# Long convolutions with Toeplitz matrices of 64 rows instead of 128, in products of 64 rows by 32 columns

## The diff under test

The Toeplitz matrices have 64 rows, and the padding ahead of each filter shrinks from 128 to 64. The groups are worked in pairs: the even group's products use the rows 0 to 63 of the array, the odd group's the rows 64 to 127. The time is cut in four blocks of 64 steps, so a group has four products per channel, of 256, 192, 128 and 64 columns. Of the four blocks of v, two already lie in g in the partitions that their product needs, and their weights are read from g directly, with its stride; the other two are copied across the partitions into vg. ScalarE makes these copies, and GpSimd has no part in the block any more. One DMA per pair loads 128 rows of 1216 contiguous elements, into six buffers. VectorE's gating is one operation per group in place of two.

```diff
@@ -1313,7 +1313,7 @@
 H_ORDER = 2
 H_EMB, H_FILT = 33, 64
-PAD = P
+PAD = P // 2
 SIN_FREQ = 10.0
 TWO_PI = (6.28125, 0.0019350051879882812, 3.0199159819567e-07)
@@ -1334,26 +1334,29 @@
     nc, B = core.nc, core.B
     assert B == 32
-    GR, RING, HELD = C // 4, 4, 7
+    GR, RING, HELD = C // 4, 4, 6
+    GP, V_RING, BLK_T, ROW = GR // 2, 3, P // 2, PAD + L
     groups = range(H_ORDER * GR)
+    group_pairs = range(H_ORDER * GP)
     with ExitStack() as ctx:
         sb, sem, pair = core.stage(ctx, "hyena")
         g = sb("g", [P, 2, B, 3 * C])
         ps = core.psum
-        toep = sb("toep", [P, HELD, 4, L])
+        toep = sb("toep", [P, HELD, 3 * ROW + L])
         stats_ok, late_ok = sem("stats_ok"), sem("late_ok")
         early, late = Chain(sem("early"), 0), Chain(sem("late"), 0)
         normed, xT_ps, xT_sb, p_ps, centred, tapped, y_ps, g_sb = (
             sem(n) for n in ("normed", "xT_ps", "xT_sb", "p_ps", "centred", "tapped", "y_ps", "g_sb"))
         toep_in = [sem(f"toep_in{r}") for r in range(HELD)]
-        v_in, conv_ps, conv_sb, turned, gated = (sem(n) for n in ("v_in", "conv_ps", "conv_sb", "turned", "gated"))
-        def load_toeplitz(sp, n):
-            base = filters[n // GR, 0, PAD - P + 1:PAD]
-            at, r = base.offset + 4 * (n % GR) * (PAD + L), n % HELD
-            sp.dma_start(toep[:, r], bass.AP(filters.tensor, at, [[1, P], [PAD + L, 4], [1, L]])).then_inc(toep_in[r], 16)
+        moved, conv_ps, conv_sb, turned, gated = (sem(n) for n in ("moved", "conv_ps", "conv_sb", "turned", "gated"))
+        def load_toeplitz(sp, m):
+            base = filters[m // GP, 0, PAD - BLK_T + 1:PAD]
+            at, r = base.offset + 8 * (m % GP) * ROW, m % HELD
+            sp.dma_start(toep[:, r], bass.AP(filters.tensor, at, [[4 * ROW, 2], [1, BLK_T], [1, 3 * ROW + L]])).then_inc(
+                toep_in[r], 16)
         with ExitStack() as ctx2:
             sb1 = lambda n, shape: ctx2.enter_context(nc.sbuf_tensor("hyena_" + n, shape, F32))
@@ -1368,8 +1371,8 @@
             @block.sync
             def _(sp):
-                for n in groups[:HELD]:
-                    load_toeplitz(sp, n)
+                for m in group_pairs[:HELD]:
+                    load_toeplitz(sp, m)
             @block.gpsimd
             def _(pool):
@@ -1477,43 +1480,40 @@
         with ExitStack() as ctx2:
             sb2 = lambda n, shape: ctx2.enter_context(nc.sbuf_tensor("hyena_" + n, shape, F32))
-            vg = sb2("vg", [P, RING, 2, 4, B])
+            vg = sb2("vg", [P, V_RING, 2, 2, 4, B])
             conv = sb2("conv", [P, RING, L])
             block = ctx2.enter_context(nc.Block())
-            def channels(n, part):
+            low, high = slice(0, BLK_T), slice(BLK_T, P)
+            def channels(n, part, rows=slice(0, P)):
                 at = part * C + 4 * (n % GR)
-                return [g[:, half, :, at:at + 4].rearrange("p b j -> p j b") for half in range(2)]
+                return g[rows, :, :, at:at + 4].rearrange("p h b j -> p h j b")
             @block.sync
             def _(sp):
-                for n in groups[HELD:]:
-                    sp.wait_ge(conv_ps, n + 1 - HELD)
-                    load_toeplitz(sp, n)
-            @block.gpsimd
-            def _(pool):
-                for n in groups:
-                    reach(pool, conv_ps, n + 1 - RING)
-                    reach(pool, gated, n + 1 - GR)
-                    for half, v in enumerate(channels(n, H_ORDER)):
-                        last = pool.tensor_copy(vg[:, n % RING, half], v)
-                    last.then_inc(v_in, 1)
+                for m in group_pairs[HELD:]:
+                    sp.wait_ge(conv_ps, m + 1 - HELD)
+                    load_toeplitz(sp, m)
             @block.tensor
             def _(pe):
-                def convolve(n):
-                    u = n % RING
-                    pe.wait_ge(toep_in[n % HELD], 16 * (n // HELD + 1))
-                    reach(pe, v_in, n + 1)
-                    reach(pe, conv_sb, n + 1 - RING)
-                    for half in range(2):
-                        for j in range(4):
-                            last = pe.matmul(ps[32 * j:32 * j + 32, u, half * P:L], vg[:, u, half, j, :],
-                                             toep[:, n % HELD, j, 0:L - half * P], start=(half == 0),
-                                             stop=(half == 1), skip_group_check=True)
+                def convolve(m):
+                    pe.wait_ge(toep_in[m % HELD], 16 * (m // HELD + 1))
+                    reach(pe, gated, 2 * (m - GP) + 2)
+                    reach(pe, moved, m + 1)
+                    reach(pe, conv_sb, 2 * m + 2 - RING)
+                    for block_t in range(4):
+                        half, upper = block_t // 2, 1 - block_t % 2
+                        for rows, n in ((low, 2 * m), (high, 2 * m + 1)):
+                            in_place = channels(n, H_ORDER, rows)
+                            for j in range(4):
+                                v = (in_place[:, half, j, :] if upper == n % 2
+                                     else vg[rows, m % V_RING, upper, half, j, :])
+                                last = pe.matmul(ps[32 * j:32 * j + 32, n % RING, block_t * BLK_T:L], v,
+                                                 toep[rows, m % HELD, ROW * j:ROW * j + L - block_t * BLK_T],
+                                                 start=(block_t == 0), stop=(block_t == 3), skip_group_check=True)
                     last.then_inc(conv_ps, 1)
                 def turn(n):
@@ -1525,31 +1525,46 @@
                                             conv[:, u, half * P:(half + 1) * P], core.col("ident"))
                     last.then_inc(turned, 1)
-                for n in groups:
-                    convolve(n)
-                    if n:
-                        turn(n - 1)
+                for m in group_pairs:
+                    convolve(m)
+                    if m:
+                        turn(2 * m - 2)
+                        turn(2 * m - 1)
+                turn(groups[-2])
                 turn(groups[-1])
             @block.scalar
             def _(act):
-                for n in groups:
+                def move(m):
+                    reach(act, conv_ps, m + 1 - V_RING)
+                    reach(act, gated, 2 * (m - GP) + 2)
+                    act.activation(vg[low, m % V_RING, 1], channels(2 * m, H_ORDER, high), ACT.Copy)
+                    act.activation(vg[high, m % V_RING, 0], channels(2 * m + 1, H_ORDER, low), ACT.Copy).then_inc(moved, 1)
+                def keep(n):
                     u = n % RING
-                    reach(act, conv_ps, n + 1)
+                    reach(act, conv_ps, n // 2 + 1)
                     reach(act, turned, n + 1 - RING)
                     act.activation(conv[:, u, :].rearrange("p (h t) -> p h t", h=2),
                                    ps[:, u, 0:L].rearrange("p (h t) -> p h t", h=2)[:, :, ::-1],
                                    ACT.Copy).then_inc(conv_sb, 1)
+                for m in group_pairs[:V_RING]:
+                    move(m)
+                for m in group_pairs:
+                    keep(2 * m)
+                    keep(2 * m + 1)
+                    if m + V_RING < len(group_pairs):
+                        move(m + V_RING)
             @block.vector
             def _(dve):
                 for n in groups:
                     reach(dve, turned, n + 1)
-                    reach(dve, v_in, n + 1)
                     y = ps[:, RING + n % RING, 0:L].rearrange("p (h j b) -> p h j b", h=2, j=4)
-                    for half, (v, x) in enumerate(zip(channels(n, H_ORDER), channels(n, n // GR))):
-                        last = dve.tensor_tensor(v, y[:, half], x, ALU.mult)
-                    last.then_inc(gated, 1)
+                    v, x = channels(n, H_ORDER), channels(n, n // GR)
+                    dve.tensor_tensor(v, y, x, ALU.mult).then_inc(gated, 1)
         DEPTH = 4
         vT_ps, vT_sb, out_ps, added = (sem(n) for n in ("vT_ps", "vT_sb", "out_ps", "added"))
```

## The computation

```python
res = (u @ w_in.T + b_in).transpose(0, 2, 1)
res = _depthwise_conv3(res, conv_w, conv_b).reshape(B, ORDER + 1, D, L)
x, v = res[:, :-1], res[:, -1]
h = _hyena_filter(L, D, w1, b1, w2, b2, filt_bias, filt_decay)   # ORDER x D x L
n_fft = 2 * L
for n in range(ORDER):
    v_fft = jnp.fft.rfft(v, n=n_fft, axis=-1)
    h_fft = jnp.fft.rfft(h[n], n=n_fft, axis=-1)
    y = jnp.fft.irfft(v_fft * h_fft, n=n_fft, axis=-1)[..., :L]
    v = y * x[:, n]
return v.transpose(0, 2, 1) @ w_out.T + b_out
```

## Baseline

| what | value |
|---|---|
| median of 3 runs | 2004.48 us |
| the profiled execution's own time | 2004.86 us |
| its span in the profile | 2003.1 us |
| mean granted TensorE clock of it | 0.941 |
| busy: TensorE / VectorE / ScalarE / GpSimd | 1635.8 / 1495.8 / 1156.8 / 255.7 us |
| products of the convolutions (L1514), first to last | about 1254.6 to 1348.3 us |
| transposes (L1524) end, next block's TensorE work begins | 1350.5 us |
| loads of Toeplitz tiles | 64, of 512 KB each |

### Profiler output for the unedited kernel

How to read it: one execution, slowest core, us unless ns; L and a number is a source line. 1 busy time by engine, 2 the same in 40 slices (tenths; PEclk the granted TensorE clock), 3 DMA queues, 4 the chain that set the end, 5 groups by cost and what they waited for, 6 DMA issues and landing times. The chain is left out here.

```text
span 2003.1 us, 42930 instructions
## 1 busy us (share of the span) xinstructions
PE 1635.8 (82%) x16609; PEld 1117.7 (56%) x16609; DVE 1495.8 (75%) x3304; ACT 1156.8 (58%) x2041; POOL 255.7 (13%) x393
## 2 busy tenths in 40 slices
PE   3999997677777888857777566887979999999698
PEld 2444443455554665635555455446756777777576
DVE  6555455999995888879999677457764888888765
ACT  2888886556653232136666498225854555655387
POOL 1000000000002333300000011540011222222100
PEclk9999998899997999969999799998987999999899
DMA  5000000000000000001111300990000000000011
GB/s 191 2 2 2 2 2 1 1 1 1 1 1 1 1 1 1 1 0 43 32 32 37 100 1 1 299 302 1 0 0 2 3 3 3 3 3 3 2 37 47
DMA packets 60232, 58.28 MB, mean 29 GB/s; under 512 B 1936, under 2 KB 59536, under 8 KB 59664
## 3 DMA queue, kind: packets, MB, share of 16 engines
q1 hardware_dynamic: 60048, 55.72, 8.7%
HBM read 46.93 MB, written 8.78 MB: 28 GB/s over the span
## 5 line engine op out<-in xcount | busy, mean ns | idle before, releaser
L636 ACT ACTIVATE spike_w<-banks 128x1024 f32<-128x1024 f32 x256 | 244.6, 1025 | 46.6 <-PE banks L671 45.6
L1946 ACT ACTIVATE gqa_pr<-banks 128x768 f32<-128x768 f32 x128 | 104.1, 813 | 82.9 <-PE banks L2077 82.9
L1018 PE MATMUL banks<-wguT,fp_xqT 128*128 128x352 f32 x256 | 124.1, 573 | 25.9 <-ACT fp_xqT L957 22.0
L685 PE MATMUL banks<-spike_w,spike_vp 128*32 128x256 f32 x2048 | 137.9, 387 | 3.1 <-ACT spike_w L636 1.4
L1673 DVE SCALAR_TENSOR_TENSOR ternary_hl<-banks,ternary_hr 128x512 fp32r<-128x512 f32 x128 | 86.1, 691 | 63.4 <-ACT ternary_hr L1716 63.1
L1847 POOL TENSOR_TENSOR gqa_pr<-gqa_pr 128x256 f32<-128x256 f32 x128 | 92.9, 726 | 299.0 <-ACT gqa_pr L1946 299.0
L1874 DVE RECIPROCAL gqa_total<-gqa_total 128x128 f32<-128x128 f32 x128 | 120.0, 942 | 1.5 <-ACT gqa_total L1952 1.5
L155 DVE BATCH_NORM_STATS2 st<-x 128x6 f32<-128x128 f32 (+1 forms) x512 | 110.0, 280 | 10.4 <-DMA x<-scratch 5.8
L1859 DVE TENSOR_REDUCE gqa_nmx<-banks 128x2 f32<-128x256 f32 x128 | 52.3, 409 | 79.7 <-PE banks L2066 79.7
L1019 PE MATMUL banks<-wguT,fp_xqT 128*128 128x352 f32 x256 | 111.4, 521 | 0.0
L1029 PE MATMUL banks<-weights,fp_hq 128*128 128x128 f32 (+1 forms) x384 | 56.6, 286 | 62.7 <-DVE fp_hq L864 48.0
(11 more groups left out here) (270 smaller groups left out, 4449.8 us busy)
## 6 DMA issues: line engine op xcount, KB each, us to landing
hyena_toep<-filters SPq DMA_DIRECT2D x64, 512.0 KB, 8.8
x<-in_x SPq DMA_DIRECT2D x4, 1024.0 KB, 13.2
scratch<-x SPq DMA_DIRECT2D x16, 256.0 KB, 2.1
x<-scratch SPq DMA_DIRECT2D x16, 256.0 KB, 2.7
out<-x SPq DMA_DIRECT2D x16, 256.0 KB, 2.3
weights<-in_wf SPq DMA_DIRECT2D x1, 1551.0 KB, 8.1
raw_weights<-in_wr SPq DMA_DIRECT2D x1, 1187.5 KB, 13.3
raw_weights<-in_wr SPq DMA_DIRECT2D x1, 1120.0 KB, 14.5
```

Of the source, the lines that this page charges most:

```text
L636: act.activation(w[:, u % RING, 2 * half:2 * half + 2, :, :].rearrange("p g m n -> p (g m n)"), banks_of(u, half).rearrange("p a n -> p (a ...
L685: last = pe.matmul(outs[32 * g:32 * g + 32, :], vp[:, s % 2, mh, UNITS * g + j, :], w[:, u % RING, g, mh, :], start=(j == 0 and mh == 0), ...
L1018: pe.matmul(gate[:, half, :], xT_half, core.wguT[:, 0:FFN], start=True, stop=True)
L1946: act.activation(pr[:, n % 2, u, :, 0:ROW], Y2, ACT.Exp).then_inc(expd, 1)
```

## A guess before measuring

The convolutions, 96 us bound by Toeplitz loads, would become bound by TensorE: 32 pairs x 2.15 us is 69 us, plus about 3 us, 72 us, so 24 us less: 1981 us, range 1967 to 1993.

## Timing with the edit

New time over old: 1.1118, so slower.

The changed kernel takes 2227.31 us (median of 4 runs, 2223.62 to 2235.04), the kernel before 2004.33 us (4 runs): a ratio of 1.1118, 95% interval 1.1073 to 1.1163. It is 223 us slower. The profiled execution's span is 2221.8 us, the mean granted clock 0.887.

The account below looks back on a forecast made before the run.

Parts of the forecast that it names:

- at the same rate that is 1.79 us per pair: Toeplitz loads in the long convolutions: 0.62 MB per pair at 347 GB/s, 1.79 us against 3.0, so loads leave the path.
- the forecast of 24 us less: The two rounds of long convolutions: 72 us in place of 96 us.
- TensorE, 2.15 us per pair: Next bound of the convolutions: 1.32 us of products, 0.74 us of transposes and 0.1 us added, some 2.15 us.
- the 0.1 us that was added for twice as many instructions: Part of TensorE's time per pair in the convolutions: 0.1 us for twice as many products and weight loads.
- the way in which the prediction saw itself fail: Row halves don't overlap on TensorE: 3.4 us per pair, stretch 110 us, kernel 2018 us; slower by over 0.5%: chance 0.04.
- ScalarE, 1.7 us per pair: In the convolutions: two evictions of 0.38 us and two copies of about 0.45 us, fitting under 2.15 us.
- VectorE, 1.4 us per pair: Gating in the convolutions, two halves made one operation: at most 2 x 0.87 us, rather 1.4 us per pair.
- The stretch of 72 us: Both rounds of long convolutions: 32 x 2.15 is 69 us, plus about 3 us for first copies and longer tail.

## Afterwards

### Why the prediction was wrong

It forecast 1981 us, range 1967 to 1993. Measured were 2227.31 us.

**The main cause: each load of a pair ran on two of sixteen DMA engines.** The step that failed reads: a pair loads 0.62 MB in place of 1.05 MB, "at the same rate that is 1.79 us per pair". The bytes were right, the rate was not: 53 GB/s in place of 347, 11.7 us per pair, and 26 of the 32 pairs had to wait for such a load, 214.5 us in all. The stretch grew from 96 to 320 us. What the diff changed in the load beside the bytes was the length of its rows, and long rows alone made the loads of the kernel before faster (407 GB/s in place of 347), and the order of the source's dimensions: 128 rows outermost before, 2 groups outermost after. Put alone into the kernel before (with rows of 4096 bytes), two blocks outermost made 2495.69 us out of 1996.38 us, with a DMA share (the mean busy share of the sixteen engines) of 0.13 and 52 GB/s; in the changed kernel, two loads of 64 rows per pair brought it back to 2002.9 us, and with four blocks outermost in each of them the share was 0.26, 104 GB/s, and the time 2074.12 us. Outermost sizes of two, four and 64 or more give 53, 104 and 229 GB/s or more.

The Trainium skill states this rule, in the page DMA: Bandwidth & Descriptors, section Why a DMA increments its semaphore by 16 and not by 1: the number of engines is the largest one up to 16 that divides the slowest dimension, other than one of size 1, of source and destination. The traces agree: shares of 0.13 and 0.26, and two and four packets under way at once, for outermost dimensions of 2 and 4 in the source. The destination had 128 or 64 partitions throughout, so its part of the rule was not tried.

**Had the loads been spread, would the forecast of 24 us less have held?** Partly. With two loads of 64 rows per pair the kernel equals the one before (ratio 0.9993, 0.9975 to 1.001). With one load of 128 rows, which takes the odd group's rows from the even group's filters but moves the same bytes, it is 0.9914 of it, about 17 us less: 1987.29 us, inside the forecast range. It computes with wrong filters, though, so no correct kernel here has the gain. With loads for the first six pairs alone the stretch takes 71.6 us. Term by term:

- TensorE, 2.15 us per pair: it takes 1.94 us when nothing holds it up, 1.35 us of products (1.32 forecast), 0.59 us of transposes (0.74) and nothing for the 0.1 us that was added for twice as many instructions. The two row halves do run side by side, so the way in which the prediction saw itself fail (3.4 us per pair) did not come about.
- ScalarE, 1.7 us per pair: it needs about 2.1 us. A copy across the partitions takes 0.63 to 0.68 us on average, not 0.45; with two of them and two evictions ScalarE is busy 29.16 of 30 us where no loads run. The prediction had it "under 2.15 us, with little slack"; there was next to none.
- VectorE, 1.4 us per pair: a gating, of which a pair has two, takes 0.70 us in the trace after, as forecast.
- The stretch of 72 us: 71.6 us without reloads. That is luck: the sum went by TensorE's 2.15 us, which was too large, and the pace was set by ScalarE's 2.1 us, which had been put at 1.7.
- Not in the sum: halts of TensorE between instructions while loads run. They came to 13.9 us with loads of 64 rows, 3.6 us with loads of 128 rows and 0.8 us with none.

That the halts hang on the traffic of the loads is shown by these three kernels. That they are waits for instructions, the traces show too. The DMA queues of the profile include one for instructions, with 18 packets of 16384 bytes in the stretch of the kernel with loads of 64 rows (packets, MB, share of the engines):

```profile
q8 instruction: 18, 0.29, 1.6%
```

In the kernel with loads of 64 rows TensorE has twelve halts of over 0.6 us between the starts of two instructions; every one of them ended 1.3 to 1.6 us after such a packet had landed, and between one halt and the next lie 248 to 251 matmuls and weight loads or twice as many. With loads of 128 rows and with none the halts are shorter and fall at the same places in the instruction stream. From such a place to the start of the next packet of instructions it took 2.5 us (median of 11) with loads of 64 rows, 1.8 us with loads of 128 rows and 1.4 us without loads: the fetch starts later when loads run. That it stands behind their packets in the engines' queues is argued from this order and not shown. The change raised the demand: a pair has 64 matmul instructions of products and 64 weight loads where two groups had 32 and 32. The Trainium skill, page Runtime: NRT & Kernel Launch, section Instruction fetch mechanics, says that instructions come in blocks of 16 KiB by a DMA queue and that the cost of crossing a block's boundary is "mostly hidden". The trace agrees on the blocks; of the cost, the 13.9 us of halts with loads of 64 rows were not hidden, and the measurement decides.

### What to carry to other kernels

When a diff rewrites a DMA, look at its outermost dimension before the bytes: here a size of two in the source cost 224 us that no count of bytes would show, and the DMA share of the profile, 0.13 or two sixteenths, pointed to it at once. Spread a load over 128 partitions in one DMA where it can be done; here two DMAs of 64 partitions gave 229 GB/s and a loss of the whole gain. When the work of a pair is cut into twice as many instructions, leave room for ScalarE's copies and for TensorE's own instruction stream, whose fetches started later while loads ran.

### What the runs showed of the hardware that was not expected

- Two DMAs of 64 partitions each, at a share of 0.98, moved 229 GB/s; one DMA of 128 partitions with the same rows moved 268 GB/s at a share of only 0.76, with landing times of 4.4 us for twice the bytes. The packets of 4864 bytes took 334 ns in the first and 187 ns in the second (medians of the trace's packets). With four blocks outermost the same loads of 64 partitions, as many of them, kept to 187 ns, so the number of DMAs does not explain the 334 ns; they came only with 64 partitions and all sixteen engines together. The Trainium skill, page SBUF — State Buffer, section "Can I just issue two DMAs to hit both halves?", says no, since only a transfer across all 128 partitions reaches all the ports; the trace agrees in the rate and in the packets' times, and of the ports it shows nothing.
- Rows of 4096 bytes ran at 407 GB/s where rows of 1024 bytes ran at 347 GB/s, and the stretch of the kernel before fell from 96 to 83.7 us by this alone (one run).
- In the changed kernel, where TensorE waited about 8 us before each pair, the granted clock of the windows fell to 0.53 to 0.58, near the 1.2 GHz level; a pair's products then took 2.45 us (1349.24 to 1351.69 us) in place of 1.35 us. Beside 11.7 us per load this cost next to nothing.
